# Attention over groups of three batches, and expert results stored from ScalarE's queue

### What does this kernel compute?

```python
# attention: 16 batches, 16 heads, S = 38
scores = jnp.einsum('bhqd,bhkd->bhqk', q, k) / jnp.sqrt(D)
topv = jax.lax.top_k(scores, S // 2)[0]
keep = (scores >= topv[..., -1:]) & (scores >= thr)
attn = jax.nn.softmax(jnp.where(keep, scores, -jnp.inf), axis=-1)
out = jnp.einsum('bhqk,bhkd->bhqd', attn, v)
...
# experts: each token goes to the one with the highest router logit
gate, up = jnp.split(jnp.einsum('eth,ehf->etf', masked_inputs, gate_up_proj), 2, axis=-1)
expert_out = jnp.einsum('etf,efh->eth', up * jax.nn.silu(gate), down_proj)
```

### Which lines change?

- Batches form groups: batch 0 alone, then 1 to 3, 4 to 6, ..., 13 to 15. The masked, unnormalised probabilities of a group lie side by side (128 rows x 114). One set of five transposes serves a group.
- The values lie in a block-diagonal image: batch b of a group on partitions 38b to 38b + 37 and in column block b, zeros elsewhere, and a column of ones per head. So one product per head gives three batches' results and row sums: 114 x 38 with 114 x 51.
- The blank image is loaded once; a batch's values then come in pieces of 16 columns (64 bytes). There is one image buffer.
- VectorE divides by the sums once per group, reading the accumulators; its sum and reciprocal of every batch and GpSimd's multiplication go. ScalarE no longer copies the result.
- The loops of the stage are unrolled in the source on every engine.
- Each expert's result is stored from ScalarE's queue right after ScalarE's copy, instead of from SyncE's queue.

```diff
             def turn_probs(g):
+                w = len(members(g)) * T
+                pe.wait_ge(pm_ready, GB * g + 1)
...
+                    ins = nc.tensor.transpose(ps(2 + 2 * (g % 2), tile * P, (tile + 1) * P, w),
+                                              pm[:, g % 2, tile, 0:w], ident[:])
...
             def values(g):
+                pe.wait_ge(v_loaded, 16 * (GB * g + 1))
+                    at = (hh % 8) * m * (HD + 1)
+                    ins = mm(ps(6 + hh // 8, at, at + m * (HD + 1), T), ptS[0:m * T, g % 2, hh * T:(hh + 1) * T],
+                             vS[0:m * T, 0:m, hh], start=True, stop=True)
...
+            scores(0)
+            scores(1)
+            project_v()
+            scores(2)
+            for g in range(NG):
+                turn_probs(g)
+                scores(GB * g + 3)
+                values(g)
+                scores(GB * g + 4)
+                scores(GB * g + 5)
+                turn_out(g)
...
+            for g in range(NG):
+                if g >= 1:
+                    sp.wait_ge(pv_mm, g)
+                for b, n in enumerate(members(g)):
+                    sp.dma_start(vS[b * T:(b + 1) * T, b, :, 0:HD], v_img[n].rearrange("t (h c) -> t h c", h=NH))\
+                      .then_inc(v_loaded, 16)
...
+            def divide(g):
+                dve.wait_ge(pv_mm, g + 1)
...
+                v.reciprocal(rinv[0:T, :, 0:8 * m], o[:, :, :, HD]).then_inc(rinv_ready, 1)
+                dve.wait_ge(rinv_ready, g + 1)
+                for u in range(2):
+                    ins = v.tensor_tensor(
+                        oS[0:T, 0:m, u * P:(u + 1) * P].rearrange("p b (h c) -> p h b c", h=8),
+                        o[:, u, :, 0:HD].rearrange("p (h b) c -> p h b c", h=8),
+                        rinv[0:T, u, 0:8 * m].rearrange("p (h b) -> p h b", h=8).unsqueeze(3)
+                        .broadcast_to([T, 8, m, HD]), ALU.mult)
...
+            for n in range(B):
+                topk(n)
+                if n % GB == 0 and n:
+                    divide(n // GB - 1)
+            keep_mask(B - 1)
+            divide(NG - 1)
...
-            def store_y(e, s):
-                sp.wait_ge(ys_ready, e + 1)
-                sp.dma_start(ys_dram[bass.ds(e * C, C)], ysS[0:C, s % 2]).then_inc(ys_out[s % 2], 16)
-            pipeline_rings(sp, [(load_x, 0), (load_next, 0), (store_y, 3)], more)
+            pipeline_rings(sp, [(load_x, 0), (load_next, 0)], more)
...
                 fn(ysS[0:C, s % 2], ps(6 + s % 2, 0, D, C), ACT.Copy).then_inc(ys_ready, 1)
+                act.wait_ge(ys_ready, e + 1)
+                act.dma_start(ys_dram[bass.ds(e * C, C)], ysS[0:C, s % 2]).then_inc(ys_out[s % 2], 16)
```

More of the change, by code:

```diff
@@ L42 @@
 ROW = HG * NV * CW
+GB = 3
+NG = 1 + (B - 1) // GB
 F32 = mybir.dt.float32
@@ L105, in pipeline_rings, with group_of, members @@
                 fn(more * RING + (NE + k - lag), (k - lag) % RING)
+def group_of(n):
+    return (n + GB - 1) // GB, (n - 1) % GB if n else 0
+def members(g):
+    return range(GB * g - GB + 1, GB * g + 1) if g else range(1)
 def scan_groups(j, group):
@@ L213, in build @@
         without8, without16 = carve(r2, 4160, 5, T), carve(r2, 4350, 5, T)
[L214 to L218, removed]
+        ex, keep = carve(r2, 4540, 2, 5, T), carve(r2, 4920, 2, 5, T)
+        pm = carve(r2, 5300, 2, 5, GB * T)
+        ptS = carve(r2, 6440, 2, NTOK)
+        vS = carve(r2, 7656, GB, NH, HD + 1)
+        oS = carve(r2, 8472, GB, D)
+        mx = carve(r2, 9240, 2, 5, 24)
+        scS = carve(r2, 9480, 2, 5, T)
         shT = carve(r2, 0, KF, NP)
@@ L235, in build @@
         fst = sb("fst", [P, NT, 6])
-        nb, cthr, rinv = sb("nb", [P, 2, 5]), sb("cthr", [P, 2, 5]), sb("rinv", [P, 2, 5])
+        nb, cthr, rinv = sb("nb", [P, 2, 5]), sb("cthr", [P, 2, 5]), sb("rinv", [P, 2, 8 * GB])
         lg, oh, rt1 = sb("lg", [P, NT, NE]), sb("oh", [P, NT, NE]), sb("rt1", [P, NT, NE])
@@ L293, in build @@
             "q_mm", "q_ready", "v_mm", "v_ready", "v_out")]
-        v_loaded = [sem("v_loaded0"), sem("v_loaded1")]
-        qm_zero, qm_ready, sc_mm, sc_ready, nb_ready, keep_ready, exp_ready, pm_ready, rinv_ready, pn_ready = [
+        v_blank, v_loaded = sem("v_blank"), sem("v_loaded")
+        qm_zero, qm_ready, sc_mm, sc_ready, nb_ready, keep_ready, exp_ready, pm_ready, rinv_ready = [
             sem(n) for n in ("qm_zero", "qm_ready", "sc_mm", "sc_ready", "nb_ready", "keep_ready", "exp_ready",
-                             "pm_ready", "rinv_ready", "pn_ready")]
-        top_step, sum_ready = sem("top_step"), sem("sum_ready")
+                             "pm_ready", "rinv_ready")]
+        top_step = sem("top_step")
         pt_mm, pt_ready, pv_mm, pv_ready, ot_mm, ot_ready, ao_mm = [sem(n) for n in (
@@ L464, in _ @@
             sp.wait_ge(f2_mm, NT)
+            sp.dma_start(vS[0:GB * T], a["vblank"].rearrange("p (b h c) -> p b h c", b=GB, h=NH)).then_inc(v_blank, 16)
             for e in range(EARLY, RING):
@@ L471, in _ @@
             v_img = v_dram[0:NTOK].rearrange("(t b) c -> b t c", b=B)
[L473 to L479, removed]
+            sp.wait_ge(v_blank, 16)
+            for g in range(NG):
[4 more added lines that the diff above has]
+                      .then_inc(v_loaded, 16)
             sp.wait_ge(ctl_ready, 1)
@@ L779, in project_v, with scores @@
                           lambda k: wat[:, 2, k], KD).then_inc(v_mm, 1)
-            def scores(n, s):
+            def scores(n):
+                if n >= B:
+                    return
+                s = n % 2
                 pe.wait_ge(qm_ready, n + 1)
-                if past(n, 2):
+                if n >= 2:
                     pe.wait_ge(sc_ready, n - 1)
@@ L791, in scores, with turn_probs @@
                 ins.then_inc(sc_mm, 1)
[L793 to L796, removed]
+            def turn_probs(g):
+                w = len(members(g)) * T
+                pe.wait_ge(pm_ready, GB * g + 1)
+                if g >= 2:
+                    pe.wait_ge(ot_ready, g - 1)
                 for tile in range(5):
-                    ins = nc.tensor.transpose(ps(2 + 2 * s, tile * P, (tile + 1) * P, T), pm[:, s, tile], ident[:])
+                    ins = nc.tensor.transpose(ps(2 + 2 * (g % 2), tile * P, (tile + 1) * P, w),
+                                              pm[:, g % 2, tile, 0:w], ident[:])
@@ L799, in turn_probs, with values @@
                 ins.then_inc(pt_mm, 1)
[L801 to L805, removed]
+            def values(g):
+                m = len(members(g))
+                pe.wait_ge(pt_ready, g + 1)
+                pe.wait_ge(v_loaded, 16 * (GB * g + 1))
+                if g >= 1:
+                    pe.wait_ge(pv_ready, g)
                 for hh in range(NH):
-                    ins = mm(ps(6 + s, hh * HD, (hh + 1) * HD, T), ptS[0:T, s, hh * T:(hh + 1) * T],
-                             vS[0:T, s, hh * HD:(hh + 1) * HD], start=True, stop=True)
+                    at = (hh % 8) * m * (HD + 1)
+                    ins = mm(ps(6 + hh // 8, at, at + m * (HD + 1), T), ptS[0:m * T, g % 2, hh * T:(hh + 1) * T],
+                             vS[0:m * T, 0:m, hh], start=True, stop=True)
@@ L809, in values, with turn_out @@
                 ins.then_inc(pv_mm, 1)
-            def turn_out(n, s):
-                pe.wait_ge(pv_ready, n + 1)
+            def turn_out(g):
+                m = len(members(g))
+                pe.wait_ge(pv_ready, g + 1)
                 for k in range(KD):
-                    ins = nc.tensor.transpose(ps(6 + s, 256 + k * T, 256 + (k + 1) * T),
-                                              oS[0:T, s, k * P:(k + 1) * P], ident[0:T, 0:T])
+                    for b in range(m):
+                        at = P + (k * m + b) * T
+                        ins = nc.tensor.transpose(ps(3 + 2 * (g % 2), at, at + T),
+                                                  oS[0:T, b, k * P:(k + 1) * P], ident[0:T, 0:T])
@@ L828, in _ @@
+            pe.wait_ge(ot_ready, NG)
             for j in range(NT):
@@ L1106, in _, with copy_scores @@
             load_table(ACT.Exp)
-            def copy_scores(n, s):
+            def copy_scores(n):
+                s = n % 2
                 act.wait_ge(sc_mm, n + 1)
-                if past(n, 2):
+                if n >= 2:
                     act.wait_ge(keep_ready, n - 1)
@@ L1113, in copy_scores, with exps @@
                 fn(scS[:, s].rearrange("p i k -> p (i k)"), ps(s, 0, 5 * T), ACT.Copy).then_inc(sc_ready, 1)
-            def exps(n, s):
+            def exps(n):
+                s = n % 2
                 act.wait_ge(nb_ready, n + 1)
-                if past(n, 2):
+                if n >= 2:
                     act.wait_ge(pm_ready, n - 1)
@@ L1122, in exps, with copy_probs, copy_oT @@
                 ins.then_inc(exp_ready, 1)
-                if isinstance(n, int) and n == 0:
+            def copy_probs(g):
+                act.wait_ge(pt_mm, g + 1)
+                if g >= 2:
```

(83 more changed lines are left out.)

### Where does the old version spend its time?

How to read it: one execution, slowest core, us unless ns; L and a number is a source line. 1 busy time by engine, 2 the same in 40 slices (tenths; PEclk the granted TensorE clock), 3 DMA queues, 4 the chain that set the end, 5 groups by cost and what they waited for, 6 DMA issues and landing times. The chain is left out here.

```text
span 570.2 us, 8436 instructions
## 1 busy us (share of the span) xinstructions
PE 502.1 (88%) x2718; PEld 362.6 (64%) x2718; DVE 324.3 (57%) x1216; ACT 147.2 (26%) x402; POOL 183.3 (32%) x206
## 2 busy tenths in 40 slices
PE   3973888989899967899978799999998999999996
PEld 2752345546455554446836689898755659898885
DVE  0368899999999888472833867776332321101012
ACT  1123122232212132343024344434311311112110
POOL 0106575767788671000311434333110030000003
PEclk9977799999999985799978555555555799999999
DMA  8913720304030019300093000000000020079933
GB/s 256 391 45 72 226 72 1 112 1 129 1 115 19 10 25 331 111 2 0 1 358 130 10 7 7 7 9 7 7 0 0 1 70 20 28 252 312 310 118 101
DMA packets 36888, 52.34 MB, mean 92 GB/s; under 512 B 9441, under 2 KB 30379, under 8 KB 35860
## 3 DMA queue, kind: packets, MB, share of 16 engines
q1 hardware_dynamic: 36372, 50.55, 27.1%
q0 software_dynamic: 480, 1.31, 0.8%
HBM read 44.05 MB, written 9.90 MB: 95 GB/s over the span
## 5 line engine op out<-in xcount | busy, mean ns | idle before, releaser
L517 PE MATMUL psum<-r 128*128 128x80 f32 (+2 forms) x432 | 69.8, 319 | 0.7 <-ACT r L1092 0.7
L1719 POOL TENSOR_TENSOR sr<-r 128x512 f32<-128x512 f32 x38 | 48.8, 1284 | 44.0 <-DVE r L1357 44.0
L517 PEld LDWEIGHTS psum<-r 128*128 128x128 f32 (+1 forms) x432 | 57.0, 182 | 8.1 <-ACT r L1092 1.1
L640 PE MATMUL psum<-r,ident 128*128 128x512 f32 x76 | 43.1, 650 | 11.7 <-POOL r L1707 11.6
L1616 DVE TENSOR_TENSOR r<-r,psum 128x320 f32<-128x320 f32 x16 | 7.8, 487 | 78.4 <-ACT r L1184 78.4
L644 PE MATMUL psum<-r,ident 128*128 128x512 f32 x76 | 42.4, 641 | 10.5 <-DVE r L1344 9.9
L788 PE MATMUL psum<-r 128*128 128x38 f32 x192 | 40.5, 389 | 6.1 <-POOL r L1755 5.3
L655 PEld LDWEIGHTS psum<-sr,ident 128*128 128x128 f32 x320 | 40.1, 191 | 8.9 <-issue 7.4
L788 PEld LDWEIGHTS psum<-r 128*128 128x128 f32 x192 | 38.4, 303 | 8.0 <-POOL r L1755 6.2
L655 PE MATMUL psum<-sr,ident 128*128 128x128 f32 (+1 forms) x320 | 42.1, 277 | 0.5 <-POOL sr L1719 0.5
L1707 POOL TENSOR_TENSOR r<-r 128x512 f32<-128x512 f32 x38 | 40.1, 1058 | 0.0
(11 more groups left out here) (244 smaller groups left out, 900.9 us busy)
## 6 DMA issues: line engine op xcount, KB each, us to landing
r<-in_gate_up SPq DMA_DIRECT2D x8, 1024.0 KB, 5.2
r<-in_down SPq DMA_DIRECT2D x12, 512.0 KB, 6.7
packed_dram<-r SPq DMA_DIRECT2D x4, 768.0 KB, 3.2
r<-packed_dram SPq DMA_DIRECT2D x3, 768.0 KB, 5.0
xs_dram<-in_zero SPq DMA_DIRECT2D x16, 128.0 KB, 2.6
w1t<-in_gate_up SPq DMA_DIRECT2D x2, 1024.0 KB, 5.4
sr<-in_down SPq DMA_DIRECT2D x4, 512.0 KB, 7.4
w2t<-in_gate_up SPq DMA_DIRECT2D x2, 1024.0 KB, 7.2
```

Of the source, the lines that this page charges most:

```text
L517: ins = mm(dst, lhs(k), rhs(k), start=(k == 0), stop=(k == chunks - 1))
L640: mm(ps(x_bank(t), 0, ST), ident[:], kv[t % 2], start=True, stop=False)
L1719: g.tensor_tensor(dst, s4(state[t % 2]), along_i(tcol(t, PR)), ALU.mult).then_inc(sr_ready, 1)
```

### What were the times without the change?

| | |
|---|---|
| Median of 3 runs | 569.85 us (569.54 to 575.38) |
| Profiled execution: its time / its span | 571.98 us / 570.2 us |
| TensorE matmul busy over the span | 502.1 us (88%) |
| VectorE / ScalarE / GpSimd busy | 324.3 / 147.2 / 183.3 us |
| Selections of batches 3 to 15 begin | 322.63 to 398.75 us, 6.34 us apart on average |
| Mask of the last batch / output projection begins | 403.47 / 414.17 us |
| Granted TensorE clock, 320 to 440 us / 460 to 540 us | 0.50 / 1.00 of full speed |
| VectorE's sum of probabilities / its reciprocal, per batch | 352 / 189 ns |
| Expert stage, first to last matmul | about 465 to 556 us |

### What was expected?

TensorE paces the attention before; afterwards TensorE and VectorE come out level at 15 us per group, so selection ends near 387 us instead of 403.5. With 0.3 us for stores, 15 to 16 us saved: 554.5 us, range 548.5 to 561.

### What happened to the run time?

Faster: a run takes 4.6% less time than it did.

The kernel after takes 546.43 us (median of 4 runs, 546.24 to 548.2), the kernel before in 4 runs on the same chip 572.62 us (569.54 to 577.21): a ratio of 0.9543, with a 95% interval of 0.9462 to 0.9625. Against the 569.85 us that the prediction started from, that is 23.4 us less. In the two profiled executions the span falls from 570.2 to 544.4 us.

A forecast was written before the change was run, and what follows sets the result against it.

The forecast's parts named there:

- The two engines come out level, so neither hides the other's hops fully; I take 15 us per group: Attention, groups of three batches: TensorE 14.4 us and VectorE 14.5 us, so 15 us per group, 5.0 us per batch.
- VectorE's term: Attention: VectorE loses sum and reciprocal, 4.4 us per batch with the hop, gains a 1.3 us division: 14.5 us per group.
- 14.4 us forecast: Attention, TensorE per group: scores 8.3, result transposes 1.3, probabilities' transposes 1.6, values 3.2 us; 14.4 us instead of 19.
- less some overlap: Attention before the change: TensorE's passes of 2.8, 2.3, 1.3 and 0.4 us overlap somewhat, giving 6.3 us per batch.
- spread the division evenly: Attention: VectorE's division of about 1.3 us per group sits in the per-batch pace; fourteen batches from 317 us take 70 us.
- selection ending at 387: Attention: selection ends near 387 us instead of 403.5; the total saving was put at 15 to 16 us.
- The values were costed by columns: Attention, TensorE: by columns loaded plus streamed, a group's value passes take 3.2 us, against 2.3 us per batch before.
- The tail: After the last selection: keeps its 10.7 us, as one larger group replaces three small ones.
- The stores: Expert stage: stores leave SyncE's queue, but TensorE waits only 1.2 us for rows there; 0.3 us counted.
- the clock as it was: TensorE's granted clock: left unchanged, half speed through the attention.
- The way to a slower kernel: Attention: 64-byte value loads into one buffer; at 22 us, groups 3 us longer than before, kernel near 585 us; slower: 0.03.

### Why was the prediction right in its direction and too small in its size?

The forecast was 554.5 us with a range of 548.5 to 561. The kernel took 546.43 us, faster than the whole range.

**The main cause was foreseen.** The 23.4 us come mainly from the attention, where TensorE set the pace: doing the probabilities' transposes and the value products once for three batches shortens its work. With these passes of TensorE alone put back into the changed kernel, it took 561.42 us instead of 546.43 (in later runs, with the kernel before at 569.67 us): 15.0 us of the gain are those passes. A group of three batches then needed 18.4 us of TensorE at half clock (19.0 before) where VectorE needs 14.6.

**The step that failed: "The two engines come out level, so neither hides the other's hops fully; I take 15 us per group".** The forecast put TensorE and VectorE level in each group of three batches and added time for waits between them. VectorE's term was right, 14.5 us forecast against 14.61 measured from one group to the next. TensorE's was too high: 14.4 us forecast, 12.59 measured when the third round of VectorE's selection was left out and TensorE paced the stage. Each part was oversized: scores 7.68 us instead of 8.3, transposes 1.25 instead of 1.6, values 2.87 instead of 3.2, result transposes 0.79 instead of 1.3. The forecast took busy time per pass from each group of matmuls. Such times overlap: in the kernel before the four groups' add up to 85.6 us in a window of 80 us. The forecast allowed for that ("less some overlap") in the kernel before only. Its added columns were too dear as well (below). With 2.0 us of slack TensorE stays out of VectorE's way, so VectorE runs without a gap, at 4.46 us per batch. The forecast also spread the division evenly, 70 us for fourteen batches. Only three full divisions and a small one lie between the third selection and the last threshold, and the stretch took 66.5 us. These two are 3.5 us of the miss. Another 1.5 us is a slip in adding up: selection ending at 387 instead of 403.5 us saves 16.5 us, and with the 0.3 us for the stores that gives 553.05 us; the forecast counted 15 to 16 and came to 554.5.

**VectorE really is the new limit.** When a sum and a reciprocal of 0.54 us together replaced two small memsets in each batch, the batch grew from 4.46 to 4.78 us and the kernel to 552.48 us. So taking those two operations away is itself part of the gain. Behind TensorE's old limit it would probably have bought nothing, as VectorE waited 1.6 to 1.7 us for scores in every batch; that was not tried.

**The values were costed by columns: right in kind, too high in size.** At half clock one value pass took 70 ns before (38 rows; 38 columns loaded, 16 streamed), 90 ns after (114 rows; 38 and 51), and 68 ns in the kernel with the passes back (114 rows; 38 and 17): 2.24 us / 32, 2.87 / 32, 6.51 / 96. The 76 more rows cost nothing. The 35 more columns cost 20 ns, where the forecast's 3.2 us in place of 2.3 charged 28. The Trainium skill, in "TensorE: Matmul & The Clock Gate", section "LDWEIGHTS (loading the stationary operand)", says that a weight load takes its time by columns and not by contraction rows; the trace agrees: whole passes, load and product, took 68 ns with 114 rows against 70 ns with 38.

**The tail was right in size.** From the last selection's end to the output projection it was forecast as unchanged at 10.7 us, and took 10.42.

**The stores were undersized.** The forecast gave 0.3 us, because TensorE waits only 1.2 us for rows in the whole stage. Moving the stores alone into the old kernel gave 567.92 us against 569.67, a ratio of 0.9964 (0.9938 to 0.9989), with 1.0 us of it in the expert stage of the two profiles. SyncE's store waited for ScalarE's copy, and the row loads behind it came late. The 1.2 us of waits were the price nearly in full, not a quarter of it.

**About 3 us between the two profiles are not tied to the change.** The changed kernel's profile reaches the attention 3.4 us sooner, with a granted clock of 0.65 and 1.00 from 220 to 240 us where the kernel before had 0.50 and 0.79. A kernel with the whole change but a shorter selection showed the clocks of before and no such lead, and the kernel before with only the stores moved had a lead of 4.0 us. The forecast left the clock as it was and had no term for this. How much of it lies in the miss is not known: the profiled execution of the kernel before was itself 2.1 us above the 569.85 us that the forecast started from.

**The way to a slower kernel did not open.** The forecast named one: values loaded in 64-byte pieces, if three loads and the products behind them took 22 us. They made TensorE wait once, 1.2 us for the first group. Later a group's three loads were issued in 4.9 us (330.68 to 335.53 us), and the products that need them began 6.8 us after that (342.31).

What stays open: the 561.42 us with TensorE's passes put back still lie 8.3 us below the 569.67 of the kernel before. The stores explain 1.75. At the same clock 0.6 us per group (18.4 against 19.0) gives about 3, and a stretch of higher clock gave 2.8 us in the profiled execution (563.77 us). How that clock came about was not tried, nor what the unrolled loops do alone.

### What carries over to other kernels?

When one engine's work is cut, size both it and the next engine from periods, from where a block of work starts to where the next one starts, and not by adding up busy times of groups that overlap; whether the two come out level decides what is charged for hops. Small products that leave most of the array's rows empty (38 of 128 used) can share one pass through a block-diagonal operand: here three batches' products cost 2.87 us instead of 6.7, and a column of ones brought the row sums along. Behind the new limit every operation counts in full: 0.32 us more per batch on VectorE made the kernel 6.05 us slower.

### What had not been expected of the hardware

- Two profiled clocks for the same unchanged code: with 220 to 240 us at 0.50 and 0.79, or at 0.65 and 1.00, the attention began at about 302.6 or 299.2 us.
- In the kernel with the passes back the granted clock rose to 0.80 for five microseconds in the midst of a stretch (320 to 380 us) that otherwise ran at 0.50 (0.55 in the five before), with TensorE busy throughout the five and the ten around them; its 96 value passes then took 4.35 us instead of 6.51.
- Values loaded in 608 pieces of 64 bytes per batch raised the packets under 512 bytes from 9441 to 19175. On SyncE's queue the issue of one such load took 2.2 us in the median, where a batch's load in the kernel before took 0.24 us (the two rows below, after and before; least, median and most in ns). They cost TensorE one wait (last row: total, times, longest, us):

```profile
L493 SPq DMA_DIRECT2D r<-v_dram x16: 227/2200/2647, 310.2 to 377.1; - x16
L477 SPq DMA_DIRECT2D r<-v_dram x16: 237/238/285, 313.7 to 406.1; - x16
PE psum L824 <- DMA r<-v_dram: 1.2, 1, 1.2
```
